# Delta block: block-diagonal state matrices, and the unrotated part of the rotary step over all heads at once

## Time and profile before

| | |
|---|---|
| time before, median of 3 runs (lowest, highest) | 326.41 us (325.65, 336.42) |
| the profiled execution, its own time / span of its slowest core | 326.08 us / 324.3 us |
| spans of the 8 cores | 316.6 to 324.3 us |
| busy share of the span: PE, DVE, ACT, POOL | 84%, 63%, 44%, 27% |
| `rotate`, unrotated part (L1762), first pair of tiles on the chain of waits | 1.98 us for 4 instructions |
| `rotate`, one product over 128x512 (L1756) | 0.70 us |
| last filler product ends, `values(0)` starts (L1485) | 260.64 us |
| TT transpose of DVE ends (L1856) | 259.59 us |
| first `across` (L1516) starts, last `earlier` (L1559) ends | 263.78 us, 289.13 us |
| one scan step: PE on L1535 (8 records), DVE on L1808 | 0.28 us, 0.20 us |
| `within`, 32 records (L1543) | 0.43 us |
| idle time of DVE on L1801 / on L1802 | 7.6 us / 0.0 us |
| PE filler in 251.44 to 260.64 (L179, 128x128) | 68 records in 9.19 us |

### The profile page before, as it was taken

The page is one execution under the profiler, slowest core; times in us unless marked ns, Lnnn a source line. Parts: engine busy times, 40 slices in busy tenths (PEclk is TensorE's granted clock), DMA queues, the critical chain, the costliest instruction groups (busy, mean ns, idle before and its releaser), DMA issues. The chain is left out here.

```text
span 324.3 us, 7706 instructions; the slowest of 8 cores (316.6 to 324.3 us)
## 1 busy us (share of the span) xinstructions
PE 271.6 (84%) x3120; PEld 205.0 (63%) x3120; DVE 203.4 (63%) x524; ACT 141.5 (44%) x283; POOL 88.4 (27%) x118
## 2 busy tenths in 40 slices
PE   4999999999899777887997678896999977727991
PEld 4556666666684466782844467845889966526951
DVE  2487767640457999757479997566798922324524
ACT  2666666569125569712454687232162112000120
POOL 6811124351122742038527420101241100000101
PEclk9999999999999979997999999999886876555786
DMA  3858200000037900000004000000000000000001
GB/s 107 201 151 261 57 3 0 3 1 2 2 56 156 274 2 2 4 2 0 0 0 116 0 2 3 2 0 0 2 0 3 3 4 4 4 4 0 1 2 32
DMA packets 11012, 11.89 MB, mean 37 GB/s; under 512 B 4832, under 2 KB 7776, under 8 KB 10976
## 3 DMA queue, kind: packets, MB, share of 16 engines
q1 hardware_dynamic: 10832, 11.13, 13.5%
q10 hardware_dynamic: 144, 0.26, 0.3%
HBM read 8.77 MB, written 0.26 MB: 28 GB/s over the span
## 5 line engine op out<-in xcount | busy, mean ns | idle before, releaser
L179 PE MATMUL ps<-ident 128*128 128x128 f32 x318 | 47.0, 310 | 7.9 <-DMA ident<-in_ident 4.5
L179 PEld LDWEIGHTS ps<-ident 128*128 128x128 f32 x318 | 44.8, 224 | 9.3 <-issue 4.5
L591 DVE TENSOR_REDUCE a_negm<-ps 128x2 f32<-128x1024 f32 x32 | 38.3, 1221 | 15.4 <-PE ps L316 14.8
L492 ACT ACTIVATE a_prob<-ps 128x512 f32<-128x512 f32 x64 | 33.7, 608 | 7.0 <-PE ps L348 6.9
L993 ACT ACTIVATE b_prob<-ps,b_low_scaled,b_root 128x128 f32<-128x128 f32 x64 | 23.2, 474 | 3.6 <-DVE b_low_scaled L1135 3.6
L1064 POOL TENSOR_TENSOR b_rot<-b_rot,b_swap 128x1024 f32<-128x1024 f32 x8 | 18.9, 2357 | 17.9 <-DVE b_swap L1109 17.9
L348 PE MATMUL ps<-a_qx,a_kz 128*128 128x256 f32 x128 | 22.5, 294 | 0.8 <-ACT a_prob L492 0.2
L316 PE MATMUL ps<-a_kz,a_qg 128*128 128x512 f32 x64 | 22.3, 430 | 0.3 <-DVE a_kz L620 0.2
L348 PEld LDWEIGHTS ps<-a_qx,a_kz 128*128 128x128 f32 x128 | 18.8, 188 | 5.1 <-ACT a_prob L492 2.7
L354 PE MATMUL ps<-a_prob,a_va 128*32 128x256 f32 x256 | 17.4, 385 | 0.0
L748 PE MATMUL ps<-b_wqkv,b_h_in 128*128 128x512 f32 x32 | 14.5, 595 | 0.2 <-ACT b_h_in L1019 0.2
(11 more groups left out here) (358 smaller groups left out, 608.8 us busy)
## 6 DMA issues: line engine op xcount, KB each, us to landing
b_past<-b_v SPq DMA_DIRECT2D x14, 128.0 KB, 4.2
b_wqkv<-in_b_wqkv SPq DMA_DIRECT2D x2, 768.0 KB, 8.7
c_w_taps<-in_c_taps SPq DMA_DIRECT2D x1, 768.0 KB, 6.6
b_w<-in_b_w SPq DMA_DIRECT2D x2, 341.0 KB, 9.1
b_wo<-in_b_wo SPq DMA_DIRECT2D x2, 256.0 KB, 9.0
b_direct<-in_b_direct SPq DMA_DIRECT2D x2, 256.0 KB, 4.7
b_swap<-in_b_swap SPq DMA_DIRECT2D x2, 256.0 KB, 5.5
a_kz<-a_kg SPq DMA_DIRECT2D x8, 64.0 KB, 2.0
```

What stands on the lines that cost most here:

```text
L179: pe.matmul(m.ps[:, bank, at:at + P], m.ident[:], m.ident[:], start=True, stop=True)
L492: act.activation(prob[:, q % 3, j, :], ps[:, ex_bank(exp_item(e)), :], ACT.Exp).then_inc(s.act_served, 1)
L591: dve.tensor_reduce(negm[:, g, qt, j:j + 2], ps[:, bank:bank + 2, :], AX.X, ALU.max, negate=True).then_inc(s.dve_served, 1)
```

```diff
@@ mean_gamma
+                pe.wait_ge(s.r_spread, 1)
+                for head in range(H2):
+                    last = pe.matmul(ps[rows(head), COL, NCH:2 * NCH], w.eye[:],
+                                     r_wide[:, head, :, :].rearrange("p t c -> p (t c)"), start=True, stop=True,
+                                     tile_position=(0, 32 * head))
@@ across
+                        pe.wait_ge(s.k_spread, 4)
+                        pe.wait_ge(s.att_done, 4)
...
+                pe.matmul(ps[rows(i), ACROSS, 0:HALF], uw[:, H2 * t + i, 1, :],
+                          ka[:, t, :, :, rows(i)], start=True, stop=True, tile_position=(0, 32 * i))
                 for c in range(4):
                     head = (c + i) % H2
-                    pe.matmul(ps[rows(head), c, 0:64], uw[rows(c), H2 * t + head, 1, :], qk_att[rows(c), :, t, 1, rows(head)],
-                              start=True, stop=True, tile_position=(32 * c, 32 * head))
-                for c in range(4):
-                    head = (c + i) % H2
-                    last = pe.matmul(ps[rows(head), c, 64:96], qk[rows(c), t, 1, rows(head)],
+                    last = pe.matmul(ps[rows(head), c, 0:32], qk[rows(c), t, 1, rows(head)],
@@ scan
-                for head in range(H2):
-                    last = pe.matmul(ps[rows(head), STATE, rows(n)], mq[rows(head), n, 0, :], before[rows(head), :],
-                                     start=True, stop=True, tile_position=(32 * head, 32 * head))
-                last.then_inc(s.scan_made, 1)
+                pe.matmul(ps[:, STATE, rows(n)], mq[:, n, 0, :], N[:, 0, :] if n == 1 else state[:, n, :], start=True,
+                          stop=True).then_inc(s.scan_made, 1)
@@ earlier
-                for i in range(4):
-                    for c in range(4):
-                        head, n = (c + i) % H2, 4 * t + c
-                        if n:
...
+                for c in range(4):
+                    n = 4 * t + c
+                    if n:
+                        last = pe.matmul(ps[:, OUT + c, rows(t)], mq[:, n, 1, :], N[:, 0, :] if n == 1 else state[:, n, :],
+                                         start=False, stop=True, skip_group_check=True)
@@ TensorE, ahead of Wo
-            pe.wait_ge(s.on_done, 1)
-            for t in range(NT):
-                last = pe.transpose(ps[:, ON, tile(t)], on[:, 4 * t:4 * t + 4, :].rearrange("p h c -> p (h c)"), m.ident[:])
-            last.then_inc(s.on_turned, 1)
@@ ScalarE
+            def clear(dst, i):
+                flat = dst.rearrange("p t c a k -> p (t c a k)") if dst is ka else dst.rearrange("p n a k -> p (n a k)")
+                act.activation(flat[:, 8 * P * i:8 * P * (i + 1)], scratch[:].to_broadcast([P, 8 * P]), ACT.Copy,
+                               scale=0.0).then_inc(s.zeroed, 1)
+            def copy_rows(t):
+                act.wait_ge(s.rows_done, 4 * t + 4)
+                act.activation(N[:, 4 * t:4 * t + 4, :], ps[:, 0:4, 0:32], ACT.Copy).then_inc(s.rows_read, 1)
...
+            clear(mq, 3)
+            act.wait_ge(s.zeroed, 4)
+            for c in range(4):
+                act.activation(ka[rows(c), :, c, 0, :], qk[rows(c), :, 1, :], ACT.Copy).then_inc(s.k_spread, 1)
@@ VectorE, rotate
-                for head in range(H2):
-                    own = lambda a: a[:, 2 * p:2 * p + 2, :, rows(head)].rearrange("p t j c -> p (t j) c")
-                    dve.scalar_tensor_tensor(out=own(qk), in0=own(tok_qk), scalar=w.rest[:, head:head + 1], in1=own(qk),
-                                             op0=ALU.mult, op1=ALU.add).then_inc(s.based, 1)
+                dve.tensor_tensor(by_head(sq), by_head(tok_qk),
+                                  w.rest[:].unsqueeze(1).unsqueeze(3).to_broadcast([P, 4, H2, HD2]),
+                                  ALU.mult).then_inc(s.based, 1)
...
+                dve.tensor_tensor(pair(qk, p), pair(qk, p), pair(sq, p), ALU.add).then_inc(s.based, 1)
@@ VectorE, across_in
-                flat = lambda a: a[:, 4 * t:4 * t + 4, :, :].rearrange("p n a c -> p n (a c)")
-                dve.tensor_tensor(flat(mq), flat(kq), ps[:, 0:4, 0:64], ALU.subtract).then_inc(s.across_read, 1)
-                dve.tensor_copy(N[:, 4 * t:4 * t + 4, :], ps[:, 0:4, 64:96]).then_inc(s.across_read, 1)
+                for head in range(H2):
+                    own, n = rows(head), slice(4 * t, 4 * t + 4)
+                    dve.tensor_tensor(mq[own, n, :, own], kq[own, n, :, :],
+                                      ps[own, ACROSS, 0:HALF].rearrange("p (n a c) -> p n a c", n=4, a=2),
+                                      ALU.subtract).then_inc(s.across_read, 1)
@@ VectorE, after on
+            dve.wait_ge(s.on_done, 1)
+            dve.transpose(onT[:], on[:].rearrange("p n d -> p (n d)")).then_inc(s.on_copied, 1)
```

More of the change, by code:

```diff
@@ L1314, in delta_block @@
     VALUES, XT, COL, MIX, KQ, GRAM, UW, STATE, OUT = 0, 6, 6, 7, 4, 2, (4, 6, 4, 6), 7, 0
-    CORNERS = S // 2
+    CORNERS, ACROSS = S // 2, 5
     ON, CORE, DT, GATE, UP, DOWN = 0, (1, 4, 5, 6), 2, (4, 5, 6), (7, 0, 1), (2, 3, 4, 5)
@@ L1331, in delta_block @@
      s.x_done, s.dn_ready, s.d_turned, s.d_copied, s.gates, s.ups, s.silu, s.h_done, s.downs, s.z_done,
-     s.out_done, s.scratch_set, s.low_set, s.low_done, s.uw_fixed, s.uw_final) = phase.new(
+     s.out_done, s.scratch_set, s.low_set, s.low_done, s.uw_fixed, s.uw_final, s.zeroed, s.k_spread, s.rows_read, s.r_spread, s.r_turned) = phase.new(
         "xn_ready x_turned xp_low xp_high padded projected v_projected columns gated gated_v frac f_squared "
@@ L1338, in delta_block @@
         "ups silu h_done downs z_done out_done scratch_set "
-        "low_set low_done uw_fixed uw_final")
+        "low_set low_done uw_fixed uw_final zeroed k_spread rows_read r_spread r_turned")
     chain = Count(phase.one("dve"))
@@ L1348, in delta_block @@
     vb, rb, tb = (sb(n, [P, 36]) for n in ("vb", "rb", "tb"))
-    by_v, by_k, rq, rq2, f_scale = (sb(n, [P, NT, H2]) for n in ("by_v", "by_k", "rq", "rq2", "f_scale"))
-    kq, mq = sb("kq", [P, NCH, 2, 32]), sb("mq", [P, NCH, 2, 32])
+    by_v, by_k, f_scale = (sb(n, [P, NT, H2]) for n in ("by_v", "by_k", "f_scale"))
+    kq, mq = sb("kq", [P, NCH, 2, 32]), sb("mq", [P, NCH, 2, P])
+    ka = sb("ka", [P, NT, 4, 2, P])
+    r_wide, rq, rq2 = sb("r_wide", [P, H2, NT, 4]), sb("rq", [P, NCH]), sb("rq2", [P, NCH])
     a_mask, A = sb("a_mask", [P, G, 32]), sb("A", [P, 32, G])
@@ L1373, in delta_block @@
     by_two = lambda a: a.rearrange("p (m two) c -> p m two c", two=2)
-    outputs = lambda: ps[:, OUT:OUT + H2, 0:P].rearrange("p h (t c) -> p t h c", c=32)
-    by_head = lambda a: a.rearrange("p (t h) c -> p t h c", h=H2)
+    outputs = lambda: ps[:, OUT:OUT + 4, 0:P].rearrange("p c (t d) -> p t c d", d=32)
+    by_chunk = lambda a: a.rearrange("p (t c) d -> p t c d", c=4)
     by_e = lambda a: a.rearrange("p t h -> p (t h)")
@@ L1466, in mean_gamma @@
                 for t in range(NT):
-                    last = pe.matmul(ps[:, COL, 4 * t:4 * t + 4], wide[:, 4 * t:4 * t + 4, :].rearrange("p h c -> p (h c)"),
-                                     w.chunk_mean[:], start=True, stop=True)
+                    pe.matmul(ps[:, COL, 4 * t:4 * t + 4], wide[:, 4 * t:4 * t + 4, :].rearrange("p h c -> p (h c)"),
+                              w.chunk_mean[:], start=True, stop=True)
+                pe.wait_ge(s.r_spread, 1)
[3 more added lines that the diff above has]
+                                     tile_position=(0, 32 * head))
                 last.then_inc(s.g_mean, 1)
@@ L1478, in values @@
                 elif t == 1:
-                    pe.wait_ge(s.g_copied, 1)
+                    pe.wait_ge(s.r_turned, 1)
                 else:
@@ L1510, in across @@
                     if t == 0:
-                        pe.wait_ge(s.att_done, 2)
-                    else:
-                        pe.wait_ge(s.across_read, 2 * t)
+                        pe.wait_ge(s.k_spread, 4)
+                        pe.wait_ge(s.att_done, 4)
+                    else:
+                        pe.wait_ge(s.across_read, 4 * t)
+                        pe.wait_ge(s.rows_read, t)
+                pe.matmul(ps[rows(i), ACROSS, 0:HALF], uw[:, H2 * t + i, 1, :],
+                          ka[:, t, :, :, rows(i)], start=True, stop=True, tile_position=(0, 32 * i))
                 for c in range(4):
                     head = (c + i) % H2
-                    pe.matmul(ps[rows(head), c, 0:64], uw[rows(c), H2 * t + head, 1, :], qk_att[rows(c), :, t, 1, rows(head)],
-                              start=True, stop=True, tile_position=(32 * c, 32 * head))
-                for c in range(4):
-                    head = (c + i) % H2
-                    last = pe.matmul(ps[rows(head), c, 64:96], qk[rows(c), t, 1, rows(head)],
+                    last = pe.matmul(ps[rows(head), c, 0:32], qk[rows(c), t, 1, rows(head)],
                                      uw[rows(c), H2 * t + head, 0, :], start=True, stop=True,
```

(81 more changed lines are left out.)

## The result

The kernel after took 342.28 to 345.32 us, against 325.65 to 326.42 us before. The ratio is 1.0547, with a 95% interval of 1.0505 to 1.0588: 5.5% slower, some 18 us. A number of runs on these chips have two or four cores that run at a lower granted clock from before the delta block on; they are left out of these times and of every ratio, and where a kernel had no other runs I read only the stretch of the change, on cores that kept their clock up to it.

The account below looks back on a forecast made before the run. TensorE's fixed order was taken to bound the delta block, above all 263.78 to 289.13 us. 17 us go and 19 us come, near +1 us net, giving 327 us, range 320 to 334 us.

Parts of the forecast that it names:

- 17 us that go: Delta block: small products of `across`, `scan` and `earlier`, holes, transposes with their copy, and rotary time removed, together 17 us.
- 19 us that come: Delta block: wide `across` products, full-weight `scan` and `earlier` records, four-piece `across_in` and `mean_gamma` products, together 19 us.
- The price of a full-weight product: `scan` and `earlier`: 58 records with full weights cost about 8 us.
- The yardstick: Eight full-weight records that took 1.1 us in the profile before, used to price 58 in `scan` and `earlier`.
- way to slower: Clock 0.50 in 278 to 283.7 us nearly doubles wide products: about 8 us more, 335 us; slower by over 2%: 0.18.
- The wide products of `across`: `across`: 16 products of 256 columns, 32 records, cost 7 to 8 us, by 32 such records in `convolve`.
- `across_in`: Four instructions for one, overlapped, some 0.8 us more each time; TensorE waits four times: 3 us more.
- The holes: `earlier` has a 2.09 us hole, taken for slow instructions; 270 fewer of some 900 stage records save 4 us.
- The clock: Whole forecast: the granted clock stays about as it is.
- The rotary step: Rotary step: loses 0.6 us on the chain.
- What was put at nothing or nearly: Clearing, spreading k and the longer att fit into idle time; four products in `mean_gamma` add 0.4 us.
- The transpose of `on`: One VectorE transpose replaces transposes of 1.13 us and their copy: 0.8 us less.

## Why the prediction was wrong

The forecast was 327 us with a range to 334 us, from 17 us that go and 19 us that come (2 us net, which it rounded to 1). The kernel took 342.3 us at the least; the ratio is 5.5% over before. The stretch named here is the one from the first `across` to the last `earlier`; figures on the chain of the kernels before and after are of core 4 where no core is named.

**The main cause** is the products of `scan` and `earlier` with block-diagonal 128x128 weights and only 32 columns. With them alone turned back into four 32x32 products each, the fastest run fell from 342.3 to 330.0 us, and the stretch from 40.6 to 29.0 us. With `mq` stored compactly besides, so that `across_in` is one VectorE instruction again, it took 325.85 us against 326.03 us before (one run each). Those two undo the whole loss.

Point by point:

- *The price of a full-weight product.* The forecast took 58 records at the pace of eight that took 1.1 us, 0.14 us each, so 8 us. They took 13.7 us on the chain, 5.7 us more, the most that any single cost was off by: 30 records of `earlier` in 6.59 us are 0.22 us each. The yardstick ran at a granted clock of 0.81, and most of this stretch is at 0.50, 1.2 GHz, before and after alike; 0.14 us at 0.81 are 0.22 us at 0.50. The forecast named that clock but charged it only in its way to slower. This step failed. The rest of the gap is in `scan`, where a step is a lone pair that VectorE waits for: 0.34 to 0.41 us at full clock and 0.56 to 0.64 us at 0.50, against 0.28 us by the yardstick. The number of columns moved doesn't matter here. On core 4 of the kernel before, at a clock of 1.00, records with 128x128 weights start 0.112 us apart, with 4 columns (L1467) and with 128 (L1438). Each run of eight, with the latency of its last record (start us, us, what):

```profile
246.38 1.06 PE L1438 MATMUL ps<-c_w_mix_diag,c_frac 128*128 128x128 f32 x8
247.27 0.95 PE L1467 MATMUL ps<-c_w_chunk_mean,c_wide 128*128 128x4 f32 x8
```

At 0.50 those of `earlier`, with 32 columns, and those of `Wo` (L1619), with 128, both start 0.213 us apart. So the weights set the price. The mean weight load of `earlier` is 333 ns with 128 columns; at the same clock most loads with 32 columns take 135 to 141 ns, with 32 rows (L1551, L1527) or 128 rows (L1523). The Trainium skill has, in "TensorE: Matmul & The Clock Gate", section "LDWEIGHTS (loading the stationary operand)", that a weight load takes time by the columns of the weights and not by their rows. The trace agrees in kind: 2.4 to 2.5 times the time for four times the columns, and no more for four times the rows.
- *What it took the place of.* Four 32x32 products on the diagonal overlap: with `scan` and `earlier` turned back, 120 records of `earlier` took 2.1 us at the same clock of 0.50, 18 ns each, against 220 ns. Four of them do the work of one full record, so they take a third of its time. The 14 steps of `scan` took 7.2 us with one full product each, and 2.2 us with four small ones.
- *The wide products of `across`.* The forecast had 7 to 8 us for 32 records, from records of the same 256 columns in a dense row. They took 11.5 us on core 4, 0.55 us a pair at full clock and 0.99 us at 0.50, and 13.1 us on the slowest core. What they replaced was counted with its busy time of 5.4 us, and was only 2.1 us of the chain. So the step cost 9.4 us net where the forecast had some 2 us; the holes that go with it (below) give 7.0 us of that back.
- *The products for N.* They were not changed, and the forecast has no term for them. On the chain they went from 1.7 to 3.6 us; they stand behind a wide pair now, and no longer mixed with small products for mq. No run sets this term apart.
- *`across_in`.* The forecast had 3 us more, with the four pieces partly overlapping. They follow one another, 1.8 us each time in place of 0.4, and TensorE waits for the last: 6.7 us against 2.5 us with the copy of N. The term was under-sized by 1.2 us.
- *The holes.* Their cause was called slow supply of instructions, and 4 us less were counted. All 7.0 us of them went. The size was too small, and this was the one gain that exceeded its forecast by much. That it hangs on the number of TensorE records, or on how densely they stand, fits the runs: 7.0 us with the 840 records of before (33 per us of the stretch), 7.5 us with 840 when all products are small again, 1.8 us with 744 (30 per us) when only `across` is wide and `mq` compact, 0.8 us with 666 (20 per us) when only `across` is small, none with the 570 of the kernel after (14 per us). Number and density were not varied apart. What fills the holes isn't seen in a trace.
- *Which costs add up.* The wide `across` alone turned back gave 6 to 7 us of the stretch. Yet with `scan`, `earlier` and `across_in` turned back and `across` left wide, the stretch was 24.3 us, and 25.4 us or more with `across` small too. So the wide product is dear beside full-weight products, at a clock of 0.50, and about even at a clock near 0.9, where the holes that it saves pay for it.
- *The clock.* The forecast that it stays about as it was is right: 0.87 and 0.51 before, 0.85 and 0.50 after. Without the full-weight products of `scan` and `earlier` it was 1.00 and 0.84; with the wide products of `across` alone turned back, 0.72 and 0.50. With `scan` alone turned back, on a chip with a ceiling of 0.81, it was 0.70 and 0.62. Why it falls isn't settled by these runs; that it is higher where wide products stand beside small ones, without full-weight ones of 32 columns, is what they show.
- *The rotary step.* The forecast had 0.6 us less on the chain. In the traces the two calls on VectorE take 0.65 us more (first product to the first sum of squares 6.8 us before, 7.45 us after), as the new product and sum take 1.23 and 1.04 us beside GpSimd's part of the step, and the sum 0.69 us once that is done. With the rotary part alone changed, the kernel before took 0.9975 of its time, so no loss; the two calls were longer there too, 7.8 us against 7.2 to 7.3 us. The forecast's sign holds there, its mechanism does not.
- *Ahead of the stretch.* The first `across` starts 2.2 us later on core 4. 0.65 us are those two calls. The other 1.5 us come at the start of the elimination: GpSimd's two products for `vk` ran beside VectorE's block transpose before (247.3 to 249.4 us), and run beside the first small elimination instructions after (249.6 to 251.6 us). The forecast had a small gain here. I didn't try this by itself.
- *What was put at nothing or nearly.* From the end of VectorE's last transpose ahead of the first `across` to that product it is 3.1 us before and after, so clearing, spreading k and the longer att did fit beside other work. The four products added to `mean_gamma`, forecast at 0.4 us, are not on the chain.
- *The transpose of `on`.* Forecast 0.8 us less; from the end of `on` to the first product with `Wo` it went from 1.8 to 0.8 us, 1.0 us less. This step was right.

## What to carry to other kernels

Packing four small products into one block-diagonal product pays in instructions, not in time of the array: with 32 columns a 128x128 weight load is the cost, and here records of four 32x32 tiles came twelve times as fast (18 against 213 ns at a clock of 0.50). Price a record by rows at the clock of the stretch it will stand in, and take away only what the replaced work holds of the chain, not its busy time. A block-diagonal layout also has to be written, and a VectorE instruction on 32 partitions cost what one on 128 did (417 against 421 ns), so four blocks cost four times.

## What the hardware showed that I had not expected

- With float32 weights of 128x128, records with 4, 32 or 128 columns moved all keep one pace, which goes with the clock: 0.112 us at 1.00, 0.133 us at 0.81, 0.213 us at 0.50.
- A stretch of small products can gain clock from wide ones: with products of 128 rows by 256 columns among the 32x32 ones the granted clock was 0.93 over the stretch, with small ones only 0.65 (0.69 in the kernel before).
- VectorE on 32x256 took 417 ns, on 128x256 421 ns, and four such in a row that nothing orders, each on its own 32 partitions, started 0.44 to 0.45 us apart.
- Two VectorE instructions of 128x15 took 1.02 us with GpSimd busy on a 128x512 product; two of 128x14 took 0.26 us once it was done.
